# 25,000 edges on 125 partitions of 200 instead of 128 partitions of 196, in a two-layer GNN kernel

**Profile.** How to read it: one execution, slowest core, us unless ns; L and a number is a source line. 1 busy time by engine, 2 the same in 40 slices (tenths; PEclk the granted TensorE clock), 3 DMA queues, 4 the chain that set the end, 5 groups by cost and what they waited for, 6 DMA issues and landing times.

```text
span 2114.1 us, 45720 instructions
## 1 busy us (share of the span) xinstructions
PE 1692.6 (80%) x13740; PEld 1478.0 (70%) x13740; DVE 1465.7 (69%) x5883; ACT 1009.9 (48%) x2064; POOL 1261.7 (60%) x1004
## 2 busy tenths in 40 slices
PE   4958888887676676620599999999999999999991
PEld 1238877776576566620488889888888888888881
DVE  6969989897677666720477777777767767677660
ACT  0014445443333333310376666767666656666561
POOL 2023323268888878865443433378888888888854
PEclk9979999998888888865799999999999999999996
DMA  7989999856565565545999999955555555555543
GB/s 242 318 295 336 323 334 326 270 103 107 99 109 103 98 105 101 102 50 94 335 326 333 342 336 339 336 114 97 95 94 92 97 94 97 92 97 94 95 65 39
DMA packets 140468, 376.43 MB, mean 178 GB/s; under 512 B 31392, under 2 KB 95657, under 8 KB 127529
## 3 DMA queue, kind: packets, MB, share of 16 engines
q0 software_dynamic: 84672, 128.51, 33.9%
q1 hardware_dynamic: 27452, 208.63, 27.4%
q10 hardware_dynamic: 28304, 38.85, 7.0%
HBM read 323.36 MB, written 258.12 MB: 275 GB/s over the span
## 4 chain that ended last, share of the span: by engine, by line
POOL 21%; PE 18%; issue 11%; DMA 3%; ACT 0%; DVE 0%; ACTq 0%; POOLq 0%; DVEq 0%
POOL table_out L937 11%; POOL ends L925 10%; PE ps_h L1249 10%; PE ps_m L1263 5%; DMA table_out<-e_ring,e_targets_all 2%; PE ps_t L1236 2%; PE ps_s L1276 2%; ACT ends L1148 0%; DMA ends<-x,keys 0%; DVE e_moments L999 0%; ACT hid L1162 0%; DVE out_sum L1071 0%; ACTq L1133 0%; POOLq L935 0%; DVE out_lo L1076 0%
## 5 line engine op out<-in xcount | busy, mean ns | idle before, releaser
L925 POOL DMA_INDIRECT ends<-x,keys x392 | 399.3, 1019 | 306.9 <-PE ps_h L1249 109.0
L774 PE MATMUL ps_deg<-table,hot 128*128 128x128 bf16 x5488 | 352.9, 226 | 80.4 <-issue 72.6
L774 PEld LDWEIGHTS ps_deg<-table,hot 128*128 128x128 bf16 x5488 | 328.7, 101 | 99.7 <-issue 91.0
L467 POOL DMA_INDIRECT x<-sums_ring,targets_all x196 | 323.4, 1650 | 89.0 <-issue 63.5
L937 POOL DMA_INDIRECT table_out<-e_ring,e_targets_all x196 | 319.9, 1632 | 92.2 <-issue 55.9
L457 POOL DMA_INDIRECT rows<-in_x,row_idx x196 | 205.1, 1046 | 240.9 <-ACT normed L702 188.3
L1249 PE MATMUL ps_h<-feat_hi,w_hi 128*128 128x512 f32 x784 | 314.2, 401 | 9.4 <-DVE feat_lo L1066 4.8
L1249 PE MATMUL ps_h<-feat_lo,w_hi 128*128 128x512 f32 x784 | 310.4, 396 | 0.0
L1249 PE MATMUL ps_h<-feat_hi,w_lo 128*128 128x512 f32 x784 | 310.3, 396 | 0.0
L788 PE MATMUL ps_sum<-msg_hi,same 128*128 128x260 f32 x784 | 151.0, 322 | 137.7 <-issue 131.2
L1263 PE MATMUL ps_m<-w_hi,hid_hi 128*128 128x256 f32 x784 | 227.9, 291 | 9.8 <-DVE hid_lo L1061 8.3
(11 more groups left out here) (141 smaller groups left out, 3447.2 us busy)
## 6 DMA issues: line engine op xcount, KB each, us to landing
table_out<-x SPq DMA_DIRECT2D x400, 252.0 KB
x<-in_x SPq DMA_DIRECT2D x400, 250.0 KB
hi_row<-hi_rows ACTq DMA_DIRECT2D x49, 256.0 KB
src_row<-src_rows ACTq DMA_DIRECT2D x49, 256.0 KB
dst_row<-dst_rows ACTq DMA_DIRECT2D x49, 256.0 KB
ends<-x,keys POOLq DMA_INDIRECT x392
rows<-in_x,row_idx POOLq DMA_INDIRECT x196
x<-sums_ring,targets_all POOLq DMA_INDIRECT x196
```

The source lines that it names most:

```text
L467: pool.indirect_dma_start(out=x1_d, out_offset=bass.IndirectOffsetOnAxis(ap=targets_all[:, b, j:j + 1], axis=0), in_=sums_ring[:, b % RING ...
L774: last = nc.tensor.matmul(ps_deg[q][k][:, j * P:(j + 1) * P], hot[:, c, k, j * P:(j + 1) * P], table[:, c, part, :], start=(c == 0 and par ...
L925: pool.indirect_dma_start(out=ends[b % NE][:, n, :], out_offset=None, in_=x1_d, in_offset=bass.IndirectOffsetOnAxis(ap=keys[:, 1 - end, at ...
```

**Starting point.**

| what | value |
|---|---|
| time, median of 3 runs | 2120.95 us (2115.95 to 2121.34) |
| the profiled execution | 2115.95 us, span 2114.1 us |
| busy: PE, DVE, POOL, ACT | 80%, 69%, 60%, 48% of the span |
| layer 0, first and last scatter issued | 438.4 us, 985.5 us |
| layer 1, first and last scatter issued | 1385.2 us, 2103.8 us |
| mean GpSimd time of one call: gather layer 0, gather layer 1, scatter | 1046 ns, 1019 ns, about 1640 ns |
| scatter calls in 450 to 550 us (layer 0); in 1550 to 1650 us (layer 1) | 36; 26 |
| chain that ended last | scatters L937 11%, issue 11%, gathers L925 10%, PE L1249 10% |

**Task.**

```python
edge_index = stack([src, dst])                  # 25,000 edges, sorted by dst; 100,000 nodes of 256 values
deg = maximum(segment_sum(1, dst), 1); s = deg ** -0.5
h = maximum(layernorm(x), 0)
x = x + s * segment_sum((s * h)[dst] * edge_weight, src)          # layer 0
h = maximum(layernorm(x), 0)
feat = concat([h[dst], h[src] - h[dst]])                          # layer 1
msg = relu(feat @ W1 + b1) @ W2 + b2            # 512 -> 512 -> 256
x = x + segment_sum(msg, dst) / (segment_sum(1, dst) + 1e-8)
return x
```

**Patch.** T becomes 200 and only partitions 0 to 124 hold edges; partitions 125 to 127 hold 600 padding edges. Each array of edges is loaded by one DMA instead of two. NB becomes 50, so the loops' remainders change and every layer handles one block more. The ring of one-hot buffers has 5 places instead of 7, because T must be a multiple of twice that number.

```diff
-    T = (E + P * W - 1) // (P * W) * W
-    FULL = E // T
-    REST = E - FULL * T
-    assert FULL == P - 1 and REST > 0
+    EP = 125
+    T = E // EP
+    assert EP * T == E
     NB = T // W
+    HALF = NB // 2
...
-            HOTS = 7
+            HOTS = 5
...
-                for to, what in ((keys[:, 0, :], src), (keys[:, 1, :], dst), (weight[:], edge_weight)):
-                    sp.dma_start(to[0:FULL, :], what[0:FULL * T].rearrange("(p t) -> p t", t=T)).then_inc(edges_in, 16)
-                    sp.dma_start(to[FULL:P, 0:REST], what[FULL * T:E].rearrange("(o t) -> o t", o=1))\
-                        .then_inc(edges_in, 16)
+                sp.dma_start(keys[0:EP, 0, :], src.rearrange("(p t) -> p t", t=T)).then_inc(edges_in, 16)
+                sp.dma_start(keys[0:EP, 1, :], dst.rearrange("(p t) -> p t", t=T)).then_inc(edges_in, 16)
+                sp.dma_start(weight[0:EP, :], edge_weight.rearrange("(p t) -> p t", t=T)).then_inc(edges_in, 16)
...
-                dve.wait_ge(edges_in, 96)
+                dve.wait_ge(edges_in, 48)
...
-                with pe.Fori(0, (NB - 2) // 2) as i:
+                with pe.Fori(0, HALF - 1) as i:
                     degrees(2 * i + 2, 0)
                     sums(2 * i + 1)
                     degrees(2 * i + 3, 1)
                     sums(2 * i + 2)
-                for b in range((NB - 2) // 2 * 2 + 1, NB):
-                    if b + 1 < NB:
-                        degrees(b + 1, (b + 1) % 2)
-                    sums(b)
+                sums(NB - 1)
...
-                sums(NB - 1, (NB - 1) % 2)
+                sums(NB - 1, 1)
```

More of the change, by code:

```diff
@@ L661, in _ @@
                 step(0, 0, 0, first=True)
-                with dve.Fori(0, (NB - 2) // 2) as i:
+                with dve.Fori(0, HALF - 1) as i:
                     step(2 * i + 1, i, 1)
                     step(2 * i + 2, i + 1, 0)
-                for b in range((NB - 2) // 2 * 2 + 1, NB):
-                    step(b, b // 2, b % 2, last=b == NB - 1)
-                dup_tiles_of(NB - 1, (NB - 1) % 2)
+                step(NB - 1, HALF - 1, 1, last=True)
+                dup_tiles_of(NB - 1, 1)
                 dup_sum_of(NB - 1)
-                dup_all_of(NB - 1, (NB - 1) % 2)
+                dup_all_of(NB - 1, 1)
                 is_dup_of(NB - 1)
                 move_of(NB - 1)
-                target_of(NB - 1, (NB - 1) % 2)
+                target_of(NB - 1, 1)
                 keep_target(NB - 1)
@@ L751, in _ @@
                 step(0, 0, 0, first=True)
-                with act.Fori(0, (NB - 4) // 2) as i:
+                with act.Fori(0, HALF - 2) as i:
                     step(2 * i + 1, i, 1)
                     step(2 * i + 2, i + 1, 0)
-                for b in range((NB - 4) // 2 * 2 + 1, NB):
-                    step(b, b // 2, b % 2, last=b == NB - 1, load=b + 2 < NB)
-                to_ring(NB - 1, (NB - 1) // 2, (NB - 1) % 2)
+                step(NB - 3, HALF - 2, 1)
+                step(NB - 2, HALF - 1, 0, load=False)
+                step(NB - 1, HALF - 1, 1, last=True, load=False)
+                to_ring(NB - 1, HALF - 1, 1)
             @block.tensor
@@ L1220, in _ @@
                 for g in range(GROUPS):
-                    scale(NB - 1, (NB - 1) % 2, g)
+                    scale(NB - 1, 1, g)
             @block.tensor
```

**Estimate beforehand.** GpSimd was taken to set each layer's pace from first to last scatter. +11.6 (layer 0) +15.9 (layer 1) -4 (earlier start) = +23.5 us on the median of 2121 gave 2144 us, 8 in 10 between 2132 and 2156.

**Outcome.** The edit cost 0.97% of the run time.

The changed kernel takes 2138.01 us (median of 6 runs, 2134.32 to 2145.83) against 2119.15 us of the kernel before on the same chip: ratio 1.0097, 95% interval 1.008 to 1.0114, so about 20.6 us more (17 to 24). The two medians by themselves differ by 18.9 us; the ratio is taken over more runs (15 of the changed kernel), and the text goes by it. The profiled execution of the changed kernel took 2144.27 us, near the slow end of its runs, while the profiled one of before (2115.95 us) is near the fast end of its own; their difference of 28 us is therefore larger than that of the medians, and the experiments have to say which part of it is the change.

What follows compares the result with a forecast made beforehand.

Steps and rivals of the forecast that it cites:

- GpSimd sets the pace of both layers from their first scatter on: Both layers, first to last scatter: GpSimd issues four indirect DMAs per block of 512 edges and waits before the next.
- Layer 0: +11.6 us: Layer 0's added block: one bare block of scatters (10.2 us) plus 1.6 blocks now carrying gathers (0.9 us each).
- Layer 1: +15.9 us: Layer 1's added block: two bare groups, 12.4 us, plus eight gathers loading 2.9 more groups by about 1.2 us each, +3.5.
- TensorE, 20.5 us later, stays ahead: End of layer 1: TensorE gets 20.5 us later but still finishes ahead of GpSimd; otherwise 2149 us.
- The single-partition loads delay the start by some 6 us: Preparation: these loads hold SyncE's queue 4.8 and 4.0 us; without them VectorE starts on the keys some 6 us earlier.
- The head start is kept, net of 1.8 us for four more columns: -4 us: Preparation to first scatter: the some 6 us gain carries through, less +1.8 us for four one-hot columns; net -4.
- The columns and the shorter ring: Preparation: four more one-hot columns cost 0.44 us each, +1.8; the ring of five should cost little.
- the two layer terms: The added 50th block in each layer: +11.6 us in layer 0 and +15.9 us in layer 1.
- The strongest counter-case: Both layers: added block vanishes into GpSimd's waits, only the earlier start is left, about 2116 us; given little chance.

**Why the prediction was right.**

The forecast was 2144 us, slower by 23.5; the kernel took 2138.01 us, slower by about 20.6, inside the range of 2132 to 2156. The main cause of the outcome is the 50th block, which costs GpSimd its scatters and gathers in both layers. Taking it out of layer 1 alone made the changed kernel 18.0 us faster, taking two blocks out of layer 0 made it 26.9 us faster, or 13.5 us each. Against them stands an earlier start: the kernel before with its edge loads cut to 125 partitions, and nothing else changed in its layers, was 11.9 us faster. 18.0 + 13.5 - 11.9 = 19.6 us, and 20.6 (17 to 24) was measured. The intervals of the three terms come to about 6 us together, so that the sum meets the measured value within 1 us is partly luck.

Step by step:

- *GpSimd sets the pace of both layers from their first scatter on: it issues a block's scatters and waits for them before the next block.* Right that GpSimd sets the pace; the wait counts only in the last blocks of a layer. While gathers are interleaved, GpSimd waited for a landing 0.3 us in all between 1400 and 2020 us, and its own calls, 0.30 us apart, fill the time. In the rows of the changed kernel a block without gathers costs 10.25 us in layer 0 and two half blocks 12.44 us in layer 1, as before, and the scatter stretches follow the number of blocks alone: layer 0 took 534.8 us for 48, 546.7 to 549.6 for 49 and 559.4 to 560.1 for 50 blocks; layer 1 took 718.6 to 720.6 us for 49 and 734.6 to 738.6 for 50, over the eight profiled kernels. Whether the padding sat on one partition or on three made no difference to these.
- *Layer 0: +11.6 us.* Near: 12.3 us in the stretches of the changed kernel and the one before, 13.5 in the times. *Layer 1: +15.9 us.* A little small: 18.0 us in the times, 16.9 and 18.9 in two pairs of stretches, 17.5 between the means of the eight profiled kernels. The term added 1.2 us for the gathers in a half block, which makes 7.4 us, and showed no row for it. The kernel before spends 637.6 us from its first scatter to its last gather, which is 232 gathers / 2.75 = 84.4 half blocks of 7.55 us. That is 0.15 us more on each of 2.9 half blocks, about 0.4 us of the 2 that were missing; the rest is within what single profiles scatter.
- *TensorE, 20.5 us later, stays ahead.* Right as far as the end goes: its last matmul starts at 2105.8 and the last scatter at 2131.7.
- *The single-partition loads delay the start by some 6 us.* This step failed, in its cause and in its size. Without these three loads the kernel before took the same time (ratio 0.9998) and VectorE still began at 17.16. The long issues had moved to the third load of 127 partitions (5.21 us) and to the weight load behind it (4.28 us), so the loads of 127 partitions were the slow ones, and a long issue here marked a DMA that was stuck behind others. With 125 partitions of the same 784 bytes VectorE began at 6.47. The Trainium skill, in "DMA: Bandwidth & Descriptors", section "Why a DMA increments its semaphore by 16 and not by 1", says that a DMA is spread over the largest number of engines up to 16 that divides the slowest dimension on both sides, so that 127 partitions all fall on one engine; by that rule 125 partitions use five, which is an estimate from the page. The traces agree with it: while the loads of 127 partitions ran, the 16 DMA engines were busy 7% and moved 23 GB/s, about one engine's share (6%); with 125 partitions it was 35% and 111 GB/s, 4.8 times as much. Which engines worked was not read.
- *The head start is kept, net of 1.8 us for four more columns: -4 us.* The size missed. VectorE starts 10.9 us earlier, and with the loads cut to 125 partitions alone the program gains 11.9 us (8 to 16). By the first matmul of layer 0 (`ps_deg<-table,hot`) 8.0 us of the head start are left (127.4 against 135.4 us), and 8.2 with columns and ring as they were; where the rest went is open. The changed kernel's first scatter came only 3.4 us earlier than before, but this moment varies by more than that between profiles: 428.3 to 439.0 us in the six profiled kernels whose edges are loaded by 125 partitions (mean 433.2), 438.4 and 450.4 us in the two with 127 (mean 444.4). The columns and the shorter ring cost next to nothing: from VectorE's start on the keys to that matmul it is 121.0 us in the changed kernel and 120.7 in the kernel before with loads of 125 partitions, columns and ring as they were.

So by the times the two layer terms were 4 us too small together, and the gain at the start was put at 4 us where about 12 were measured. These errors have opposite signs and partly cancelled, so that the total came as near as 3 us is luck in part.

The strongest counter-case, that the block would vanish in GpSimd's waits, did not happen: GpSimd's waits for landing come only after the last gather, and there each group of scatters brings its own, about 3.1 us in layer 0 and 2.5 us or more in layer 1. Where gathers are interleaved there was no wait for a block to vanish in.

**What to carry to other kernels.**

Padding up to one more block costs a whole block on the engine that sets the pace, here 12 to 13.5 us in layer 0 and 17 to 19 in layer 1 for no more edges, and a cleaner layout did not pay that back; the better half of this change, a load whose partition count spreads over the DMA engines, brought 11.9 us without the extra block. That kernel left out 500 edges; one that loads all edges this way in 49 blocks was not run. Where a DMA queue's timeline shows a long issue, as here at single-partition loads that turned out harmless, try it by changing the loads ahead of it as well. When an experiment changes loop remainders, look at the packets of the instruction queues before trusting its time.

**What the hardware showed that was not expected.**

Three small loads of under 100 KB each, on 127 partitions, reached VectorE 10.7 us later than on 125 partitions (17.16 against 6.47 us). While they ran, the 16 DMA engines moved 23 GB/s together, against 111 GB/s with 125 partitions. They also held back every load queued behind them: the first weight load was issued for 4.28 us instead of 0.41.

Leaving one block out of layer 0 made the changed kernel 17 us slower (ratio 1.0178 against 1.0097): instruction loads rose from 24 to 75 packets, and in layer 1, where the DMA engines were 97 to 100% busy, VectorE stood for 4.8 to 6.5 us twice in a row at three places, and ScalarE behind it for up to 11 us. After the copy of the node table had ended, the stops came on at 1426, 1513, 1602 and 1691 us, but shorter (3.2 to 3.3 and 2.0 to 2.8 us), and GpSimd's stretch from first to last scatter hid them: 738.6 us against 737.5. The Trainium skill, in "Runtime: NRT & Kernel Launch", section "Instruction fetch mechanics", says that a taken branch whose target is outside the two pages held must fetch that page before the engine goes on. The stops in the trace are in keeping with that: the three lie 93 us apart, which is one turn of the loop of four blocks of 20.5 us and 10 to 11 us of stop; which page was missing, and on which engine first, stays open.
